# Expert tiles' rows turned by VectorE in 32x32 blocks instead of by TensorE

## The edit

A tile's rows are no longer loaded by one DMA of 128 rows x 258 numbers. Four DMAs load one column group each: 64 features of all 128 rows, onto 32 partitions, with the four groups of 32 rows side by side. A fifth loads the two numbers into a tile of their own (`ids`). VectorE then turns 32x32 blocks straight into `xsT` (`rows_turned`), for the coming tile, ahead of `pairs_of` and the product of the present one. TensorE's `rows_in` and ScalarE's `transposed_in` are gone. A partition of `xsT` now holds another feature than before, so W1 and W2 are handed over with their rows in that order.

```diff
-        xs = cut(24576, [2, ROW])
+        xs = cut(24576, [2, 4, C // 4])
+        ids = cut(28676, [2, 2])
...
             def load_tile(j):
                 row = sp.value_load(row_i[0:1, ds(j.n, 1)], min_val=0, max_val=E * REGION - P)
-                sp.dma_start(xs[:, j.slot, :], expert_in[ds(row, P), :]).then_inc(xs_loaded[j.slot], 16)
+                for q in range(4):
+                    sp.dma_start(xs[32 * q:32 * q + 32, j.slot, :, :],
+                                 expert_in[ds(row, P), C // 4 * q:C // 4 * (q + 1)].rearrange("(i r) k -> r i k", i=4)
+                                 ).then_inc(xs_loaded[j.slot], 16)
+                sp.dma_start(ids[:, j.slot, :], expert_in[ds(row, P), C:C + 2]).then_inc(ids_loaded[j.slot], 16)
...
                 for j in pair(i)[:2]:
-                    sp.wait_ge(xst_ready, j.n - 1)
+                    sp.wait_ge(xsT_ready, j.n - 1)
                     sp.wait_ge(pair_ready, j.n - 1)
                     load_tile(j)
...
-            def transposed_in(j):
-                act.wait_ge(xst_ready, j.n + 1)
-                ge(act, gt_ready, j.n - 1)
-                nc.scalar.copy(xsT[:, j.slot, :], ps[:, 4, 0:C]).then_inc(xsT_ready, 1)
...
             def pairs_of(j):
-                dve.wait_ge(xs_loaded[j.slot], 16 * j.half + 16)
-                V.tensor_tensor(other[:, j.slot:j.slot + 1], xs[:, j.slot, C + 1:C + 2], etab_f[:, ds(j.n, 1)],
+                dve.wait_ge(ids_loaded[j.slot], 16 * j.half + 16)
+                V.tensor_tensor(other[:, j.slot:j.slot + 1], ids[:, j.slot, 1:2], etab_f[:, ds(j.n, 1)],
                                 ALU.not_equal).then_inc(other_ready, 1)
...
+            def rows_turned(j):
+                dve.wait_ge(xs_loaded[j.slot], 64 * j.half + 64)
+                ge(dve, gt_ready, j.n - 1)
+                V.transpose(xsT[:, j.slot, :].rearrange("p (c i r) -> p i c r", c=CJ, i=4),
+                            xs[:, j.slot, :, :].rearrange("p i (c k) -> p i c k", c=CJ)).then_inc(xsT_ready, 1)
+
-            def gated(j):
+            def gated(j, coming):
+                if coming is not None:
+                    rows_turned(coming)
                 pairs_of(j)
...
-            def rows_in(j):
-                pe.wait_ge(xs_loaded[j.slot], 16 * j.half + 16)
-                ge(pe, xsT_ready, j.n)
-                for c in range(CJ):
-                    last = nc.tensor.transpose(ps[:, 4, c * P:(c + 1) * P], xs[:, j.slot, c * P:(c + 1) * P], ident[:, :])
-                last.then_inc(xst_ready, 1)
...
                 up(j, e, w2, 2, gt_ready, hid_ready)
-                if coming is not None:
-                    rows_in(coming)
                 if prev is not None:
                     down(prev, e_prev)
```

More of the change, by code:

```diff
@@ L389, in vit_block @@
         xs_loaded = [sem(f"xs_loaded{s}") for s in range(2)]
-        xst_ready = sem("xst_ready")
+        ids_loaded = [sem(f"ids_loaded{s}") for s in range(2)]
         xsT_ready = sem("xsT_ready")
@@ L1038, in result, with turn @@
                 nc.scalar.copy(ys[:, j.slot, :], ps[:, 6, 0:C]).then_inc(ys_ready, 1)
-            def turn(j, last, coming):
+            def turn(j, last):
                 silu(j)
@@ L1043, in turn @@
                     transposed_hidden(last)
-                if coming is not None:
-                    transposed_in(coming)
-                if last is not None:
                     result(last)
-            transposed_in(fixed(0))
-            turn(fixed(0), None, fixed(1))
+            turn(fixed(0), None)
             for n in range(1, 4):
-                turn(fixed(n), fixed(n - 1), fixed(n + 1))
+                turn(fixed(n), fixed(n - 1))
             with act.Fori(0, (NT - 8) // 4) as i:
@@ L1055, in _ @@
                 for k in range(1, 5):
-                    turn(tiles[k], tiles[k - 1], tiles[k + 1])
+                    turn(tiles[k], tiles[k - 1])
             for n in range(NT - 4, NT):
-                turn(fixed(n), fixed(n - 1), fixed(n + 1) if n < NT - 1 else None)
+                turn(fixed(n), fixed(n - 1))
             transposed_hidden(fixed(NT - 1))
@@ L1538, in pairs_of @@
                 V.tensor_tensor(pair_id[:, j.slot:j.slot + 1], other[:, j.slot:j.slot + 1],
-                                xs[:, j.slot, C:C + 1], ALU.add).then_inc(pair_ready, 1)
-            def gated(j):
+                                ids[:, j.slot, 0:1], ALU.add).then_inc(pair_ready, 1)
+            def rows_turned(j):
[6 more added lines that the diff above has]
+                    rows_turned(coming)
                 pairs_of(j)
@@ L1546, in gated @@
                 V.tensor_tensor(hid[:, j.slot, :], sil, ps[:, 2 + j.slot, :], ALU.mult).then_inc(hid_ready, 1)
[L1548 to L1552, removed]
+            rows_turned(fixed(0))
+            gated(fixed(0), fixed(1))
+            gated(fixed(1), fixed(2))
+            with dve.Fori(0, (NT - 4) // 2) as i:
+                tiles = around(i)
+                for n in range(2):
+                    gated(tiles[n], tiles[n + 1])
+            gated(fixed(NT - 2), fixed(NT - 1))
+            gated(fixed(NT - 1), None)
             for b in range(B + 1):
@@ L1949, in down, with ffn @@
                 last.then_inc(y2_ready, 1)
-            def ffn(j, e, prev, e_prev, coming):
+            def ffn(j, e, prev, e_prev):
                 pe.wait_ge(xsT_ready, j.n + 1)
@@ L1960, in ffn @@
                 up(j, e, w2, 2, gt_ready, hid_ready)
-                if coming is not None:
-                    rows_in(coming)
                 if prev is not None:
                     down(prev, e_prev)
-            rows_in(fixed(0))
             e_prev = expert(0)
-            ffn(fixed(0), e_prev, None, None, fixed(1))
+            ffn(fixed(0), e_prev, None, None)
             for n in range(1, 4):
                 e = expert(n)
-                ffn(fixed(n), e, fixed(n - 1), e_prev, fixed(n + 1))
+                ffn(fixed(n), e, fixed(n - 1), e_prev)
                 e_prev = e
@@ L1977, in _ @@
                     e = expert(tiles[k].n)
-                    ffn(tiles[k], e, tiles[k - 1], e_prev, tiles[k + 1])
+                    ffn(tiles[k], e, tiles[k - 1], e_prev)
                     e_prev = e
@@ L1982, in _ @@
                 e = expert(n)
-                ffn(fixed(n), e, fixed(n - 1), e_prev, fixed(n + 1) if n < NT - 1 else None)
+                ffn(fixed(n), e, fixed(n - 1), e_prev)
                 e_prev = e
@@ L1995, with by_groups @@
     x = g["x"]
+    def by_groups(w):
+        return w.reshape(E, 4, w.shape[1] // P, 32, w.shape[2]).transpose(0, 2, 1, 3, 4).reshape(w.shape)
     arrays = [
@@ L2008 @@
         ("o_norm", g["L0_attn_o_norm_w"].reshape(HD, 1)), ("Wg", g["L0_ffn_Wg"].T),
-        ("W1", g["L0_ffn_W1"].transpose(0, 2, 1)), ("W2", g["L0_ffn_W2"].transpose(0, 2, 1)),
+        ("W1", by_groups(g["L0_ffn_W1"].transpose(0, 2, 1))), ("W2", by_groups(g["L0_ffn_W2"].transpose(0, 2, 1))),
         ("W3", g["L0_ffn_W3"].transpose(0, 2, 1)),
```

## What the kernel has to compute

```python
scores = jnp.einsum('bsd,ed->bse', x, Wg)
topk_scores, topk_idx = jax.lax.top_k(scores, 2)
topk_probs = jax.nn.softmax(topk_scores, axis=-1)
h1 = jnp.einsum('bsd,efd->bsef', x, W1)
h2 = jnp.einsum('bsd,efd->bsef', x, W2)
expert_out = jnp.einsum('bsef,edf->bsed', jax.nn.silu(h1) * h2, W3)
```

## The kernel as it stood

| | before |
|---|---|
| time, median of 3 runs (lowest to highest) | 794.54 us (789.39 to 799.84) |
| time of the profiled execution | 796.07 us |
| its span in the profile | 794.3 us |
| TensorE matmuls busy | 582.2 us, 73% |
| VectorE busy | 427.4 us, 54% |
| ScalarE busy | 320.3 us, 40% |
| GpSimd busy | 149.0 us, 19% |
| TensorE share of the chain that ended last | 52% |
| granted TensorE clock, 540 to 750 us | 1.00 |

### Profiler output for the unedited kernel

One profiled execution on the slowest core, in us unless ns is written; L12 is line 12 of the kernel. 1 busy time (PEld: TensorE's weight loads), 2 busy tenths in 40 slices (PEclk: granted clock), 3 DMA queues, 4 the chain that ended last, 5 costly groups with the idle time before them and its releaser, 6 DMA issues.

```text
span 794.3 us, 16856 instructions
## 1 busy us (share of the span) xinstructions
PE 582.2 (73%) x6284; PEld 416.1 (52%) x6285; DVE 427.4 (54%) x1059; ACT 320.3 (40%) x709; POOL 149.0 (19%) x181
## 2 busy tenths in 40 slices
PE   2787788886995302566877578449999999999940
PEld 2665566664885202455666456316666666666620
DVE  1588899976838999942846757711111111111116
ACT  1134788876642304653834321113332332323313
POOL 3322222211030000001700006721111111111112
PEclk9898999988785755855899788569999999999985
DMA  4201111211169863033030972321111111111127
GB/s 132 63 28 40 42 41 50 64 42 45 42 150 254 202 162 100 3 60 68 3 110 7 378 255 88 127 75 40 48 46 40 46 46 46 46 41 46 47 78 260
DMA packets 56830, 68.74 MB, mean 87 GB/s; under 512 B 7952, under 2 KB 46904, under 8 KB 56384
## 3 DMA queue, kind: packets, MB, share of 16 engines
q1 hardware_dynamic: 52160, 57.32, 25.3%
q0 software_dynamic: 3520, 9.49, 3.4%
q10 hardware_dynamic: 1088, 1.05, 0.5%
HBM read 39.60 MB, written 23.66 MB: 80 GB/s over the span
## 4 chain that ended last, share of the span: by engine, by line
PE 52%; DVE 22%; ACT 7%; issue 6%; DMA 5%; POOL 4%; SPq 2%; ACTq 2%; DVEq 0%; POOLq 0%
PE ps L1932 18%; PE ps L1947 8%; PE ps L1622 4%; DVE arena L1163 3%; DVE arena L1245 3%; POOL expert_in L740 3%; PE ps L1823 2%; ACT arena L462 2%; PE ps L1940 2%; PE ps L1867 2%; PE ps L1809 2%; DVE arena L1115 2%; PE ps L1591 2%; PE ps L1701 2%; ACTq L896 2%
## 5 line engine op out<-in xcount | busy, mean ns | idle before, releaser
L1932 PE MATMUL ps<-arena 128*128 x320 | 152.5, 600 | 1.1 <-ACT arena L1023 1.1
L1538 DVE TENSOR_TENSOR pair_id<-other,arena 128x1 uint32<-128x1 f32 x40 | 6.4, 160 | 182.2 <-DMA pair_out<-arena,pair_id 182.1
L1932 PEld LDWEIGHTS ps<-arena 128*128 128x128 f32 x320 | 58.5, 193 | 43.6 <-issue 41.7
L748 POOL DMA_INDIRECT pair_out<-arena,pair_id x40 | 38.4, 960 | 206.7 <-ACT arena L1038 203.5
L1947 PE MATMUL ps<-arena 128*128 x320 | 75.8, 380 | 0.8 <-ACT arena L1033 0.8
L1163 DVE SCALAR_TENSOR_TENSOR arena<-arena,taps 128x257 f32<-128x257 f32 x144 | 64.0, 515 | 9.7 <-ACT arena L795 9.7
L1622 PE MATMUL ps<-arena 128*128 128x257 f32 x192 | 56.9, 445 | 11.7 <-ACT arena L784 5.5
L1947 PEld LDWEIGHTS ps<-arena 128*128 128x128 f32 x320 | 57.9, 191 | 7.5 <-issue 1.5
L1760 PE MATMUL ps<-arena 64*32 64x128 f32 (+1 forms) x1088 | 20.4, 282 | 49.5 <-DMA arena<-arena 45.0
L1622 PEld LDWEIGHTS ps<-arena 128*128 128x128 f32 x192 | 40.4, 220 | 25.3 <-ACT arena L795 9.5
L1028 ACT ACTIVATE arena<-ps 128x512 f32<-128x512 f32 x40 | 23.9, 597 | 54.6 <-PE ps L1932 54.6
(11 more groups left out here) (219 smaller groups left out, 1148.5 us busy)
## 6 DMA issues: line engine op xcount, KB each, us to landing
arena<-in_W SPq DMA_DIRECT2D x24, 512.0 KB, 9.0
arena<-expert_in SPq DMA_DIRECT2D x40, 129.0 KB, 2.1
arena<-pair_out SPq DMA_DIRECT2D x8, 512.0 KB, 6.8
gram<-arena SPq DMA_DIRECT2D x16, 144.0 KB, 3.8
arena<-gram SPq DMA_DIRECT2D x4, 576.0 KB, 10.1
arena<-arena SPq DMA_DIRECT2D x16, 144.0 KB
v_rows<-h SPq DMA_DIRECT2D x16, 136.0 KB, 10.2
h<-v_rows SPq DMA_DIRECT2D x4, 544.0 KB, 5.4
```

The lines of the kernel that those rows point to most:

```text
L748: nc.gpsimd.indirect_dma_start(out=pair_out, out_offset=bass.IndirectOffsetOnAxis(ap=pair_id[:, j.slot:j.slot + 1], axis=0), in_=ys[:, j.s ...
L1932: last = mm(ps[:, bank + j.slot, :], xsT[:, j.slot, c * P:(c + 1) * P], w[:, ds(e, 1), c, :].rearrange("p o f -> p (o f)"), start=(c == 0) ...
```

## Forecast, written ahead of the run

TensorE was expected to stay the limit in the expert stage. 8.6 us less over 39 tiles and about 0.3 us more at the first sum to -8.3 us: 786.5 us, range 781 to 805.

## Measured

Change in run time: -1.3%.

| | before | after |
|---|---|---|
| time, median (lowest to highest), 4 runs each | 793.88 us (789.39 to 799.84) | 783.0 us (775.73 to 783.89) |
| span of the profiled execution | 794.3 us | 781.2 us |
| TensorE matmuls busy | 582.2 us | 572.8 us |
| VectorE busy | 427.4 us | 444.5 us |
| ScalarE busy | 320.3 us | 305.2 us |

The ratio is 0.9873, 95% interval 0.9829 to 0.9917: the kernel is faster by 6.6 to 13.6 us, worked out from 793.88 us. In the later series of the experiments the kernel before ran 13 times; one of these, at 799.36 us, counts as a slow run and is left out of the median given there, 794.37 us of 12 runs.

A forecast was written before the change was run, and what follows sets the result against it.

The forecast's parts named there:

- The main cause: Expert stage, 40 tiles: TensorE has no gap; taking off its row transposes, 0.22 us a tile, saves 8.6 us over 39 tiles.
- ScalarE's copies of the turned rows: Expert stage: the ScalarE copies behind TensorE's row transposes go too; they had slack, and no saving was counted for them.
- The cost at the first tile: First expert tile: three further loads and VectorE's turn cost about 0.3 us more than what they replace.
- The new round: Expert tiles: pair_id, load issues, landing, VectorE's turn, next pair_id; closes at about 4.9 us, under TensorE's 5.6 us.
- three terms: In the round: one issue 0.34 us, landing 2.1 us, turn 0.5 us with two small id operations, from 4.0 to 4.9 us.
- That margin is thin: Expert tiles: the round of about 4.9 us lies only a little under the 5.6 us TensorE then needs.
- The forecast's way to the other side: Expert tiles: small loads and ids land 1.6 us later, round 6.5 us, kernel about 821 us; slower by over 2%: 0.21.
- the many packets: Expert loads: 640 packets a tile in place of about 128, at 62 ns each; 40 a DMA engine is 2.5 us.

## Review

### Why the prediction was right

- The main cause: TensorE sets the pace of the 40 expert tiles, without a gap from the third tile on, and the change took 0.22 us a tile off it. The forecast was 39 x 0.22 = 8.6 us less. In the two traces a tile went from 5.82 us to 5.60 us, and from the first W1 product to the last W2 product it is 221.6 us instead of 231.2 us, 9.6 us less. With two transposes a tile, of data that nobody reads, put back on TensorE and nothing else, that stretch was 230.4 us and the kernel took 792.98 us, against 794.37 us before the change in the same series. With TensorE's transposes left out of the old kernel, its loads and ScalarE copies kept, the stretch was 221.8 us and the kernel took 783.22 us.

- ScalarE's copies of the turned rows were said to have slack. They had it at every tile but the first two: the old kernel without the transposes but with those copies is as fast as the changed one, and the changed one without the copies, but with TensorE's time put back, is within noise as slow as the old one. At the second tile TensorE waited for the copy, 0.55 us idle, and its next product took 0.26 us longer than usual. These 0.8 us are most of what the measured 9.6 us have over the 8.6 us of the sum, which left them out.

- The cost at the first tile, more loads and VectorE's turn in place of the transposes and the copy, was put at 0.3 us. From the first load's issue to the first W1 product it was 3.38 us before (524.20 to 527.58) and 3.91 us after (520.45 to 524.36), so 0.53 us. The stretch from the first issue to the end of the span, which holds all that was changed, fell from 270.1 us to 260.75 us: 9.35 us for a forecast of 8.3 us. The measured medians differ by 10.9 us; the rest is within the interval of 6.6 to 13.6 us, and the stages ahead of the experts, which the change doesn't touch, vary by more than that. (The forecast's 786.5 us is 0.3 us more than 794.54 less 8.3.)

- The new round (a tile's pair_id, VectorE's number of where its results go, releases a load, whose rows VectorE turns ahead of the next pair_id) was put at 4.9 us, under TensorE's 5.6 us. It measured 4.91 us over 30 tiles, but that is partly luck, as three terms were off and cancelled. Four issues in a row are 0.5 us apart, not 0.34 us as one alone takes, so the fourth load starts 0.5 us later than reckoned. A 32 KB load lands in 1.7 us, and the last of the four is turned 1.81 us after its issue, where 2.1 us was reckoned. From the start of the turn to the end of pair_id it took 0.7 us without the wait for older results, not 0.9 us; the turn alone, put at 0.5 us, took 445 ns.

- "That margin is thin" was right: the round lies 0.7 us under TensorE's tile, as forecast, and one more load a tile used it up. The round then averaged 5.68 us and was the chain that ended last through most of the stage; with four more it was 6.84 us, and the kernel took 828.59 us. The forecast's way to the other side, loads that come 1.6 us late and about 821 us, is of that kind: a round longer than TensorE's tile does set the pace, and what didn't come about is the delay.

- That delay was feared from the many packets, at 62 ns each. They cost far less: the queue went from 52160 packets in 25.3% of 794.3 us to 75200 packets in 27.1% of 781.2 us, with the same 57.3 MB. That is 16 x (211.7 - 201.0) us = 171 us of engine time for 23040 packets more, 7.4 ns for each one added. The 62 ns were the mean of packets of 1.1 KB (57.32 MB over 52160); a packet of the new loads carries 64 numbers, 256 bytes.

- The Trainium skill, in "DMA: Bandwidth & Descriptors", section "Anatomy of one DMA — SWDGE (gpsimd) path", gives a transfer that GpSimd issues a fixed cost of about 2.0 us, most of it the wait for the last byte's receipt, whatever the amount moved. The loads here go through the hardware queue, for which that figure isn't given; their times, 1.7 us for 32 KB and 2.1 us for 129 KB, four times the data for 0.4 us more, have the same shape. What they consist of no run shows.

- The Trainium skill, in "VectorE: DVE Perf Modes", sections "The three transpose paths" and "Rules for kernel authors", says that VectorE turns 32x32 blocks only and advises TensorE for a 128x128 transpose where its result may go to PSUM. Here VectorE turned a 128x256 tile of f32 in 445 ns, hidden behind TensorE, while TensorE's 0.22 us a tile for the same stood on the path that set the end. What decided here is which engine sets the pace, not which one turns faster; the blocks are made whole by how the rows are loaded and by the order of W1's and W2's rows.

### What to carry to other kernels

Where one engine runs a loop without a gap, price a change by what it takes off that engine, by its rows in the chain of waits; here 39 x 0.22 us = 8.6 us forecast stood against 9.6 us measured. Look at the first tiles by themselves, since a copy that has slack in the steady state may have none there: that was most of the difference. Then close the loop of the work that was moved: add up from what releases a load, through each issue and the landing, to what releases the next one, and keep that sum clear of the pace-setter, since a single further load used up a margin of 0.7 us here, 0.47 us by its issue and 0.22 us by later landings. Compare such changes from the stage's first instruction on, not by one execution's total.

### What the runs showed of the hardware that I had not expected

The stages ahead of the experts, alike in all six kernels, ended at quite different times: the first expert load was issued at 516.64, 520.45, 521.35, 523.11, 524.20 and 526.51 us. In the traces before and after the change the chains of waits hold the same pieces up to TensorE's twelve matmuls of one projection step, at 193.62 us before and 193.58 us after (between 17.9 us and 23.5 us they are up to 0.85 us apart, elsewhere less than 0.1 us):

```profile
193.62 4.57 PE ps L1622 x12
```

```profile
193.58 3.12 PE ps L1630 x12
```

Each stretch's busy time in those 4 us (window, length, then PE, PEld, DVE, ACT, POOL busy with counts, granted clock, DMA share, GB/s), before and after:

```profile
194.00:198.00 4.00, 4.00 (x12) 2.98 (x11) 0.49 (x1) 1.41 (x4) 0.00 (x0) 0.60 0.25 70
```

```profile
194.00:198.00 4.00, 3.16 (x30) 2.19 (x32) 1.47 (x4) 2.25 (x6) 0.00 (x0) 1.00 0.26 69
```

In one execution TensorE was granted a mean of 0.60 of its 2.4 GHz, mostly the lower level of 1.2 GHz, for most of this step, in the other the full clock, though the two had done the same work up to there; the step took 4.57 us and 3.12 us. In the expert stage itself the granted clock was 1.00 in both, from 540 us to 740 us. This one step is 1.45 us of the 3.75 us by which the two first loads differ. How much of the spread over all six, 9.9 us, as large as what the change is worth, comes from the clock isn't shown.
